# Heads stage: the second and third blocks of positions share one Toeplitz product with a sum of values

## The diff under test

Name the Toeplitz block of distance d T(d). The second block of positions needs T(1) v0 + T(0) v1 and the third T(2) v0 + T(1) v1 + T(0) v2. The kernel after computes S = T(1) (v0 + v1) once, and then S + (T(0) - T(1)) v1 and S + (T(2) - T(1)) v0 + T(0) v2: four products in place of five, for heads 1 to 31. Head 0 keeps ten products. For this

- GpSimd forms the two differences of kernels once, in the Hyena stage, and each load of a head's Toeplitz matrices is two transfers, one for the matrix as before and one for two difference blocks, 128 x 256 elements more;
- VectorE adds two blocks of values (128 x 576) per head;
- ScalarE copies S from one pair of PSUM banks to the other (128 x 576) per head, and TensorE adds on top in both.

The order of all five bodies changes too: the second feed-forward product moves from head n-3 to head n-4 and to the front of TensorE's step, the last product with q and the last addition of a head move into the next step, and other operations move with them.

```diff
@@ -29,6 +29,10 @@
 LB = L // P
 PAIRS = 36
 TOEP = P + L
+DIFFS = 2 * 2 * P
+SSM_ROW = TOEP + DIFFS
+WINDOWS = LB
+TOEP_COLS = (WINDOWS + 2) * P
...
-                sp.wait_ge(ssm_ready, 1)
-                sp.dma_start(dram["ssm_scratch"], ssm_pad).then_inc(ssm_stored, 16)
...
+                sp.wait_ge(ssm_ready, 3)
+                sp.dma_start(dram["ssm_scratch"], ssm_pad).then_inc(ssm_stored, 16)
...
+                def ssm_kernels():
+                    pool.wait_ge(ssm_loaded, 32)
+                    pool.wait_ge(pads_made, 2)
+                    nc.gpsimd.tensor_tensor(ssm_pad[:, P:P + 1], ssm_pad[:, P:P + 1], ssm_d_col[:, :], ALU.add).then_inc(ssm_ready, 1)
+                    pool.wait_ge(ssm_ready, 1)
+                    for i, (plus, minus) in enumerate(((0, P), (2 * P, P))):
+                        nc.gpsimd.tensor_tensor(ssm_pad[:, TOEP + i * 2 * P:TOEP + (i + 1) * 2 * P], ssm_pad[:, plus:plus + 2 * P],
+                                                ssm_pad[:, minus:minus + 2 * P], ALU.subtract).then_inc(ssm_ready, 1)
...
-    return bass.AP(src.tensor, h * TOEP + 1, [[1, P], [1, L]])
+    return bass.AP(src.tensor, h * SSM_ROW + 1, [[1, P], [1, WINDOWS * P]])
+
+
+def toeplitz_diffs(dram, h):
+
+    src = dram["ssm_scratch"]
+    return bass.AP(src.tensor, h * SSM_ROW + TOEP + 1, [[1, P], [2 * P, 2], [1, P]])
...
                 def load_toep(head):
-                    src = toeplitz(dram, head.index(sp))
                     sp.wait_ge(conv_full, head.back(2).count(4, 4))
-                    sp.dma_start(toep[:, head.buf, :], src).then_inc(toep_loaded[head.buf], 16)
+                    sp.dma_start(toep[:, head.buf, 0:WINDOWS * P], toeplitz(dram, head.c)).then_inc(toep_loaded[head.buf], 16)
+                    sp.dma_start(toep[:, head.buf, WINDOWS * P:], toeplitz_diffs(dram, head.c)).then_inc(toep_loaded[head.buf], 16)
...
                     h1, h3 = n.back(1), n.back(3)
                     if n.c == 0:
                         load_ctx(n.back(-2))
-                    if h3.exists():
-                        turn_hq(h3, 0)
-                    if n.back(-3).exists():
                         load_ctx(n.back(-3))
                     if n.back(-2).exists():
                         load_x1(n.back(-2))
-                    if h3.exists():
-                        turn_hq(h3, 1)
                     if n.exists():
                         load_residual(n)
                     if n.c >= 1 and n.back(-1).exists():
                         load_toep(n.back(-1))
+                    if n.back(-4).exists():
+                        load_ctx(n.back(-4))
+                    if h3.exists():
+                        turn_hq(h3, 0)
+                    if h3.exists():
+                        turn_hq(h3, 1)
+                    if n.back(5).exists():
+                        store(n.back(5))
                     if h1.exists():
                         turn_xq(h1)
-                    if n.back(5).exists():
-                        store(n.back(5))
...
+                def product(head, tb, window, values, start, stop, seeded=False):
+                    for hh in range(2):
+                        last = nc.tensor.matmul(view(conv_bank[tb % 2][:, hh, :], 0, (ROW64, T // 2), (1, PAIRS)),
+                                                toep[:, head.buf, window * P:(window + 1) * P],
+                                                values[:, hh * T // 2:(hh + 1) * T // 2, :], start=start, stop=stop, skip_group_check=seeded)
+                    return last
+
+                def block(head, sb_):
+                    return kv[head.buf][:, sb_ * T:(sb_ + 1) * T, :]
+
+                def bank_free(head, tb):
+                    if tb >= 2:
+                        pe.wait_ge(z_done, head.count(4, tb - 1))
+                    elif head.c >= 1:
+                        pe.wait_ge(z_done, head.back(1).count(4, tb + 3))
+
                 def convolve(head, tb, blocks):
                     if head.c == 0 and tb < 2:
                         return
                     if blocks[0] == 0:
                         if tb == 0:
-                            pe.wait_ge(toep_loaded[head.buf], head.loads())
+                            pe.wait_ge(toep_loaded[head.buf], 2 * head.loads())
                             pe.wait_ge(kv_done, head.count(1, 1))
-
-                        if tb >= 2:
-                            pe.wait_ge(z_done, head.count(4, tb - 1))
-                        elif head.c >= 1:
-                            pe.wait_ge(z_done, head.back(1).count(4, tb + 3))
+                        bank_free(head, tb)
                     for sb_ in blocks:
-                        for hh in range(2):
-                            last = nc.tensor.matmul(view(conv_bank[tb % 2][:, hh, :], 0, (ROW64, T // 2), (1, PAIRS)),
-                                                    toep[:, head.buf, (tb - sb_) * P:(tb - sb_ + 1) * P],
-                                                    kv[head.buf][:, sb_ * T + hh * T // 2:sb_ * T + (hh + 1) * T // 2, :],
-                                                    start=(sb_ == 0), stop=(sb_ == tb))
+                        last = product(head, tb, tb - sb_, block(head, sb_), start=(sb_ == 0), stop=(sb_ == tb))
                     if blocks[-1] == tb:
                         last.then_inc(conv_full, 1)
 
+                def shared_product(head):
+
+                    if head.c == 0:
+                        return
+                    pe.wait_ge(kv_summed, head.count(1, 0))
+                    bank_free(head, 1)
+                    product(head, 1, 1, kv_sum[:, head.buf, :, :], start=True, stop=True).then_inc(shared_full, 1)
+
+                def second_block(head):
+                    if head.c == 0:
+                        return
+                    pe.wait_ge(seeded, head.count(1, 0))
+                    product(head, 1, WINDOWS, block(head, 1), start=False, stop=True, seeded=True).then_inc(conv_full, 1)
+
+                def third_block_far(head):
+                    if head.c == 0:
+                        convolve(head, 2, [0, 1])
+                    else:
+                        product(head, 2, WINDOWS + 1, block(head, 0), start=False, stop=False, seeded=True)
+
+                def third_block_near(head):
+                    if head.c == 0:
+                        convolve(head, 2, [2])
+                        return
+                    product(head, 2, 0, block(head, 2), start=False, stop=True, seeded=True).then_inc(conv_full, 1)
+
                 def turn_back(head):
                     pe.wait_ge(att_done, head.count(4, 4))
-                    if head.c >= 1:
-                        pe.wait_ge(g_done, head.back(1).count(4, 2))
-                    elif head.back(-1).exists():
+                    if head.back(-1).exists():
                         pe.wait_ge(qx_done, head.back(-1).count(1, 1))
+                    else:
+                        pe.wait_ge(g_done, head.back(2).count(4, 4))
...
                     elif k == 1:
-                        if head.back(-2).exists():
-                            pe.wait_ge(qx_done, head.back(-2).count(1, 1))
+                        if head.back(-1).exists():
+                            pe.wait_ge(a_steps, head.back(-1).count(3, 1))
                         else:
                             pe.wait_ge(g_done, head.back(1).count(4, 4))
                     elif k == 2:
                         pe.wait_ge(g_done, head.count(4, 1))
-                    elif head.back(-1).exists():
-                        pe.wait_ge(a_steps, head.back(-1).count(3, 1))
                     else:
                         pe.wait_ge(g_done, head.count(4, 2))
                     for dc in range(DC):
@@ -1444,36 +1500,40 @@
                     last.then_inc(ff1_full, 1)
 
                 def body(n):
-                    h1, h2, h3 = n.back(1), n.back(2), n.back(3)
+                    h1, h2, h3, h4 = n.back(1), n.back(2), n.back(3), n.back(4)
                     if n.c == 0:
                         turn_x1(n)
                         turn_ctx(n.back(-1))
                     if n.exists():
                         convolve(n, 0, [0])
-                        convolve(n, 1, [0])
+                    if h4.exists():
+                        ffn2(h4, 0)
+                    if n.exists():
+                        shared_product(n)
+                    if h4.exists():
+                        ffn2(h4, 1)
                     if h2.exists():
                         ffn1(h2, 0)
-                        ffn1(h2, 1)
                     if n.exists():
-                        convolve(n, 1, [1])
-                        convolve(n, 2, [0])
+                        second_block(n)
                     if h1.exists():
                         turn_back(h1)
                     if n.exists():
-                        convolve(n, 2, [1, 2])
+                        third_block_far(n)
```

(158 more changed lines are left out.)

## The computation

```python
def _L0_xattn_ref(k, v, q, ssm_kernel, D, head_dim):     # k = v = ctx, q = x
    H = HD // head_dim                                   # 32 heads of 8
    k_ = k.reshape(B, H, head_dim, L)                    # L = 512, B = 16
    v_ = v.reshape(B, H, head_dim, L)
    q_ = q.reshape(B, H, head_dim, L)
    kv = jnp.einsum('bhil,bhjl->bijhl', k_, v_)
    kv_f = jnp.fft.rfft(kv, n=fft_size)
    kernel_f = jnp.fft.rfft(ssm_kernel, n=fft_size)
    y = jnp.fft.irfft(kv_f * kernel_f, n=fft_size)[..., :L]
    out = y + kv * D[None, None, None, :, None]
    out = jnp.einsum('bijhl,bhil->bjhl', out, q_)
    out = jnp.transpose(out, (0, 2, 1, 3)).reshape(B, H * head_dim, L)
    return out

x = _layernorm(x + _L0_xattn_ref(ctx, ctx, x, ssm_kernel, D, 8))
x = _layernorm(x + ffn(x, w1, w2))     # 512 -> 2048 -> gelu -> 512, inputs rounded to 8 bits
```

## Baseline

| | before |
|---|---|
| time, median of 3 runs | 1065.21 us (1062.88 to 1067.54) |
| the profiled execution's own time | 1063.69 us |
| its span in the trace | 1061.9 us |
| TensorE busy | 1006.2 us, 95% |
| VectorE busy | 799.3 us, 75% |
| ScalarE busy | 599.9 us, 56% |
| GpSimd busy | 552.7 us, 52% |
| mean granted TensorE clock | 0.989 |

### One profiled run, no edit

How to read it: one execution, slowest core, us unless ns; L and a number is a source line. 1 busy time by engine, 2 the same in 40 slices (tenths; PEclk the granted TensorE clock), 3 DMA queues, 4 the chain that set the end, 5 groups by cost and what they waited for, 6 DMA issues and landing times.

```text
span 1061.9 us, 14827 instructions
## 1 busy us (share of the span) xinstructions
PE 1006.2 (95%) x4679; PEld 602.9 (57%) x4679; DVE 799.3 (75%) x1509; ACT 599.9 (56%) x728; POOL 552.7 (52%) x886
## 2 busy tenths in 40 slices
PE   3899999999999999978999999999999999999985
PEld 2455545544445555456666666666666666666641
DVE  7967975786475567657888888888888888888862
ACT  5655544112566558114666666767576767676664
POOL 5320310221000004269787887878787878787861
PEclk9999999999999999989999999999999999999998
DMA  9323655456475777441444544444444444444334
GB/s 322 61 60 120 203 152 163 145 165 194 162 227 189 241 259 255 141 143 51 105 98 113 105 113 108 115 106 117 104 117 105 109 114 101 122 99 114 76 64 91
DMA packets 178220, 144.65 MB, mean 136 GB/s; under 512 B 99988, under 2 KB 132792, under 8 KB 176120
## 3 DMA queue, kind: packets, MB, share of 16 engines
q1 hardware_dynamic: 178168, 144.00, 49.3%
HBM read 89.29 MB, written 33.70 MB: 116 GB/s over the span
## 4 chain that ended last, share of the span: by engine, by line
PE 50%; DVE 2%; POOL 1%; ACT 1%; DMA 1%; issue 1%; POOLq 0%; DVEq 0%; ACTq 0%
PE conv_bank L1398 28%; PE hq_bank L1421 9%; PE ff_bank L1442 5%; PE back_bank L1442 5%; PE back_bank L1412 1%; PE back_bank L1381 1%; PE ctx_bank L1369 1%; DMA hq_t<-hq_int 0%; POOL sum L1742 0%; DVE z L1607 0%; DVE g_max L1674 0%; POOL sum L1744 0%; ACT g L1546 0%; DMA xq_t<-xq_int 0%; ACT hq_f L1507 0%
## 5 line engine op out<-in xcount | busy, mean ns | idle before, releaser
L1742 POOL TENSOR_TENSOR sum<-z 128x640 f32<-128x640 f32 x128 | 198.2, 1549 | 11.6 <-DVE z L1619 9.6
L837 DVE SCALAR_TENSOR_TENSOR conv_all<-u,taps,conv_all 128x1024 f32<-128x1024 f32 x92 | 122.4, 1331 | 93.2 <-ACT conv_all L708 91.4
L1398 PE MATMUL conv_bank<-block_diag 128*128 128x288 f32 x628 | 167.8, 411 | 1.8 <-DVE z L1619 1.8
L1398 PE MATMUL conv_bank<-kv,block_diag 128*128 128x288 f32 x640 | 168.6, 406 | 0.9 <-DVE z L1619 0.8
L1398 PEld LDWEIGHTS conv_bank<-kv,block_diag 128*128 128x128 f32 x640 | 117.8, 190 | 31.6 <-DVE z L1619 1.8
L1398 PEld LDWEIGHTS conv_bank<-block_diag 128*128 128x128 f32 x628 | 117.3, 193 | 32.4 <-DVE z L1619 2.2
L1421 PE MATMUL hq_bank<-x_lo,hq_t 128*128 128x512 f16 x512 | 122.2, 382 | 4.7 <-DMA hq_t<-hq_int 4.7
L1674 DVE TENSOR_REDUCE g_max<-g 128x1 f32<-128x512 f32 x128 | 85.8, 673 | 41.5 <-ACT g L1546 41.5
L700 ACT ACTIVATE u<-slot_bank,bias,unscale 128x1024 f32<-128x1024 f32 x46 | 55.4, 1204 | 108.9 <-PE slot_bank L509 88.6
L1744 POOL TENSOR_TENSOR sum<-sum 128x320 f32<-128x320 f32 x128 | 111.3, 869 | 10.0
L1607 DVE TENSOR_TENSOR z<-conv_bank,qx 128x512 f32<-128x512 f32 x128 | 88.0, 687 | 34.2 <-PE conv_bank L1398 24.6
(11 more groups left out here) (181 smaller groups left out, 1676.2 us busy)
## 6 DMA issues: line engine op xcount, KB each, us to landing
x_quad<-in_w SPq DMA_DIRECT2D x10, 1024.0 KB, 8.3
v_scratch<-conv_all SPq DMA_DIRECT2D x16, 512.0 KB, 3.5
c_scratch<-v_tok SPq DMA_DIRECT2D x8, 1024.0 KB, 5.3
y<-c_scratch SPq DMA_DIRECT2D x8, 1024.0 KB, 4.9
res<-in_x SPq DMA_DIRECT2D x32, 256.0 KB, 2.9
x_scratch<-res SPq DMA_DIRECT2D x32, 256.0 KB, 3.1
block_diag<-in_ctx SPq DMA_DIRECT2D x32, 256.0 KB, 3.7
block_diag<-ssm_scratch SPq DMA_DIRECT2D x32, 256.0 KB, 3.7
```

What stands on the lines that cost most here:

```text
L837: ins = nc.vector.scalar_tensor_tensor(out=acc, in0=(u_first[kind] if n < 3 else u)[:, t0 + tap:t0 + tap + T // 2, :].rearrange("p t b -> ...
L1398: last = nc.tensor.matmul(view(conv_bank[tb % 2][:, hh, :], 0, (ROW64, T // 2), (1, PAIRS)), toep[:, head.buf, (tb - sb_) * P:(tb - sb_ + ...
L1742: nc.gpsimd.tensor_tensor(sum2[:, :, :], z[:, b, :, 0:half], z[:, b, :, half:2 * half], ALU.add).then_inc(sum2_done, 1)
```

## Expected

TensorE was taken to bound the steady heads stage; 1065.2 us less 30.1 us for 31 products gave 1035 us, and 3 us of waits plus 1 us for filling and drain gave 1039 us, range 1033 to 1055.

## Measured

New time over old: 0.9747, so faster.

| | before | after |
|---|---|---|
| time, median of 4 runs beside each other | 1066.28 us | 1038.03 us |
| lowest and highest | 1062.88, 1067.54 | 1035.69, 1040.17 |
| span of the profiled execution | 1061.9 us | 1037.3 us |
| from the first to the last turn back of a head, in the trace | 548.0 us | 518.9 us |
| one step of the steady heads stage | 17.92 us | 16.95 us |

The ratio is 0.9747, 95% interval 0.9712 to 0.9782: faster by 2.5%.

The account below looks back on a forecast made before the run.

Parts of the forecast that it names:

- its mechanism: Steady heads stage: TensorE is busy throughout, so one block product fewer, 0.97 us, shortens the step from 17.9 to 16.95 us.
- The sum of 30.1 us: TensorE's chain: one block product of 0.97 us goes for each of 31 heads, taking 1065.2 us to 1035 us.
- The allowance of 1 us for the ends: Filling and drain: 1 us of the gain lost, as the last 32 us hold only 16.76 us of TensorE work.
- The allowance of 0.1 us a step for waits, 3 us: Steady steps: TensorE waits for z and the banks, with VectorE and GpSimd near nine tenths, cost 3 us.
- the starting value: Time of the kernel before from which the forecast subtracted its gain: 1065.2 us.
- What is added lies off the path: Steady step: VectorE's sum of 0.75 us and ScalarE's copy of about 0.7 us lie off TensorE's path.
- the shares: Work in a 16.95 us step: VectorE 15.8 us, 93%; GpSimd 14.5 us, 86%; ScalarE's copy on top of 11.9 us.
- The rival: New orders chain VectorE, GpSimd and TensorE through z and banks into an 18.3 us loop, about 1077 us; slower given 0.07.

## Looking back

### Why the prediction came true, and where it did not

**The main cause.** TensorE computes one block product less for each of 31 heads, and its queue sets the step both before and after. The step fell from 17.92 to 16.95 us, by 0.97 us, exactly the time of one product (three in a row took 2.91 us). With ten products again and everything else of the new orders kept, the step was 17.92 us and the time 1065.83 us, the same as before (ratio 1.0017, 0.9999 to 1.0036); with nine it was 1038.03. The prediction took this step and this price, 0.97 us, and gave 1039 us; its mechanism held.

**The sum of 30.1 us.** 31 x 0.97 is what the product can bring if every step is bound by TensorE. The trace can be read between two marks, the first and the last turn back of a head (TensorE's four transposes of a head's result): 548.0 us before and 518.9 after, 29.1 us. The missing microsecond is in the filling and the drain. The first two and the last two of these 31 steps fell together by 3.0 us, where four products are 3.9: the first went from 15.08 to 15.06 us and the last from 15.02 to 14.44, as there other engines set the pace (with the smallest of GpSimd's additions left out they took 13.74 and 13.56 us). The allowance of 1 us for the ends was right.

**The allowance of 0.1 us a step for waits, 3 us, did not come.** Of the 27 steps between the filling and the drain 23 took 16.95 us and the other four 16.97 to 17.03, 0.2 us too much in all, and TensorE's own work in a step is 9 x 0.97 + 2 x 1.73 + 4 x 0.86 + 3 x 0.44 = 16.95 us. That the total was still within a microsecond of the forecast is partly chance. From 1065.2 us, 29.1 us less would be 1036.1 us, and the median was 1038.0. Part of that difference is the starting value, as the kernel before had a median of 1066.28 us beside the kernel after. Another part lies ahead of the stretch: the profiled run of after reached the first turn back at 483.1 us, that of before at 478.8, 4.3 us later. No run isolates why, but the traces show two things.

The first is the filling in the new orders. With ten products in the new orders the first product of head 0 came at 454.9 us, 1.7 us later than before, and yet the first turn back only at 483.0. In all five traces with the new orders it came between 480.1 and 483.1 us, in the three with the old ones between 478.8 and 480.0.

The second is the start of the run. The first product of head 0 came at 457.9 us after and at 453.1 before, and by 32 us the kernel after was already 3.6 us late: there TensorE ran at about half its rate for longer. The same four f16 products, in TensorE's timeline of after:

```profile
23.80 1.87 PE L514 MATMUL slot_bank<-x_hi,w_hi 128*128 128x512 f16 x4 [0.72 <-issue]
```

and before:

```profile
22.53 1.02 PE L509 MATMUL slot_bank<-x_hi,w_hi 128*128 128x512 f16 x4 [0.82 <-issue]
```

The windows view gives a granted clock of 1.00 there for both, but the clock record of the trace of after begins only at 29 us. The trace of the kernel with ten products in the new orders has the record, and products of 1.86 us; that of the kernel after with one product more left out has it too, and 1.02 us. Their rows from 23 to 28 us, in this order:

```profile
23.00:28.00 5.00, 4.81 (x12) 1.77 (x13) 4.33 (x15) 2.91 (x5) 0.42 (x2) 0.50 1.04 382
23.00:28.00 5.00, 4.18 (x27) 2.51 (x24) 4.92 (x17) 4.24 (x8) 0.97 (x3) 1.00 1.04 381
```

So the slow products go with the lower of the two clock levels, 1.2 GHz. The change doesn't do this: of the six other kernels that have its whole first stage, five ran these products in 1.86 or 1.87 us and one in 1.02. Nor do the slow products explain the 457.9 us, as head 0's first product fell between 453.6 and 455.6 us in those six, in the one with 1.02 us at 454.6. The first stage varies by some microseconds from run to run, and the single runs of after, 1035.69 to 1040.17 us, do too.

**What is added lies off the path: right, but with less room than the shares said.** The forecast was 0.75 us for the sum, 0.7 us for the copy, VectorE at 93% and GpSimd unchanged at 14.5 us a step. Measured: 0.75 us where nothing disturbs it, 0.62 us, VectorE 61.47 of 68.80 us, 89%, and GpSimd 60.96 of 68.80 us, which is 15.0 us in a step of 16.95. GpSimd's part was mis-sized by 0.5 us. The sum reads both of its inputs from SBUF, and where it meets an addition of GpSimd one of them waits: in 16 of 20 steps read, one addition of 0.45 us takes 0.85 to 1.04.

The timelines of the kernel after show that meeting. VectorE:

```profile
707.81 0.75 DVE L1671 TENSOR_TENSOR kv_sum<-kv 128x576 f32<-128x576 f32 x1
```

and GpSimd, where the second row is the same addition one block later, without the sum beside it:

```profile
707.97 0.90 POOL L1836 TENSOR_TENSOR att<-sum 128x128 f32<-128x128 f32 x1
...
711.78 0.45 POOL L1836 TENSOR_TENSOR att<-sum 128x128 f32<-128x128 f32 x1
```

The Trainium skill, page "SBUF — State Buffer", section "Who interferes with whom", says that a VectorE instruction with two SBUF inputs contends with a GpSimd instruction that reads SBUF, and that whoever issues first holds the shared ports for the whole instruction while the other blocks. By that rule the addition, which started 0.16 us behind the sum of 0.75, would wait 0.59 us; it lasted 0.45 us longer, so the traces agree to 0.14 us. They agree as well in that VectorE's products of 128 x 2048, which read one input from PSUM, left the same addition at 0.46 us.

**The rival was real, and the order decided it.** The strongest way to the other side was that the new orders chain VectorE, GpSimd and the banks into a loop longer than 17.9 us, about 18.3, and 1077 us. In the new orders it did not come. With nine products put into the old orders such a loop was measured: steps that settle at 18.7 to 19.1 us and 1088.3 us, 2.3% slower than before. The sum stands there in the chain ahead of z (VectorE's product of a finished block with q), the copy between banks and the next product, and costs 1.64 us as it meets GpSimd; with the sum left out the time was 1043.45 us. The new orders put the sum behind the third maximum of g, where it takes 0.75 us, and more of TensorE's other work between z of the first block, the copy and the product that needs them. The price of the sum alone is not what they save: with GpSimd's smallest addition left out in the new orders it took 1.61 us, and the step stayed at 16.95. So it seems to count that the sum is off the loop that holds TensorE; which of the moves in the five orders brings that was not tested. The new orders add nothing by themselves (1065.83 us with ten products) but are what lets the product count. The prediction's sum read the balance of shares, which could not have told these two kernels apart: both give each engine the same instructions to do.

**TensorE or GpSimd.** The chain of the page after names GpSimd for 27% of the span, and VectorE waited 34.4 us for it. Leaving out 1.3 us of GpSimd's work a step left the step at 16.95 us (1036.39 us in one run), so TensorE sets it. But leaving out a further product of TensorE brought the time only to 1035.45 us (one run) and steps of about 16.88, not 15.98: the loop through z, GpSimd's additions and VectorE lies less than 0.1 us below TensorE. With both left out the time was 1022.5 us (one run) and the steps mostly 16.3 to 16.8 us; what holds them there, VectorE by its busy share of 96%, was not isolated. The change used up the room that the other engines had.

### What to carry to other kernels

Where one engine's queue is full in the steady stage, the price of one of its operations in the chain, times the steps, is the gain, as long as the added work stays off every loop that is nearly as long; busy shares don't say that, the place in the order does. When two chains are of nearly equal length, the chain of waits may name either: take work from each in turn and see which moves the step. Before a next product is taken away, measure the floor with it simply left out: here it would bring 3 us in place of 30.

### What the runs showed of the hardware

- A VectorE addition of two SBUF operands (128 x 576, f32) took 0.75 us alone and 1.64 us when it started inside a GpSimd addition; GpSimd's additions of 0.87 and 0.45 us took 1.27 and 0.90 us when they started inside it.
- ScalarE copied 128 x 576 f32 between two pairs of PSUM banks in 0.62 us in all 31 heads, and TensorE then added onto the copied values.
- At the start of a run four f16 products of 512 columns took 1.02 us in one kernel and 1.86 or 1.87 us in six with the same first stage. The granted clock was 1.00 there with 1.02 us. In the three of the six traces whose clock record reaches that far it was 0.50; it fell at 21 to 22 us, behind a wait of TensorE for ScalarE of 1.65 to 1.96 us, which lasted 0.90 us in the fast one.
